# Totals of picks ahead of a group's logits, places of two parts moved forward, the rest of the routing in pieces between expert steps

**Profiler page.** The page is one execution under the profiler, slowest core; times in us unless marked ns, Lnnn a source line. Parts: engine busy times, 40 slices in busy tenths (PEclk is TensorE's granted clock), DMA queues, the critical chain, the costliest instruction groups (busy, mean ns, idle before and its releaser), DMA issues.

```text
span 2704.6 us, 42083 instructions
## 1 busy us (share of the span) xinstructions
PE 2105.2 (78%) x6300; PEld 1058.1 (39%) x6301; DVE 2098.3 (78%) x5514; ACT 719.2 (27%) x1950; POOL 1851.9 (68%) x1938
## 2 busy tenths in 40 slices
PE   1767767767777777766999999999999996679993
PEld 1633333333444444432222222222222222569992
DVE  8978887776677677668888888888888888876765
ACT  8611111000000000004333333333333333744440
POOL 1667777777777777766777777777777775067445
PEclk9967787877889898967999999999999999559996
DMA  4233333354444444335333333333333334347765
GB/s 117 92 93 102 103 101 101 105 144 127 133 145 145 145 145 145 105 102 161 105 105 105 105 105 104 105 104 105 105 105 105 105 105 146 109 136 236 216 195 171
DMA packets 189306, 337.36 MB, mean 125 GB/s; under 512 B 40165, under 2 KB 129447, under 8 KB 189223
## 3 DMA queue, kind: packets, MB, share of 16 engines
q0 software_dynamic: 89280, 243.91, 30.9%
q1 hardware_dynamic: 99943, 92.55, 10.7%
HBM read 273.02 MB, written 63.30 MB: 124 GB/s over the span
## 4 chain that ended last, share of the span: by engine, by line
POOL 39%; issue 18%; DMA 18%; PE 11%; DVE 3%; ACT 3%; ACTq 2%; POOLq 1%; DVEq 0%
POOL ring L523 33%; DMA ring<-h_rows,stage 9%; DMA ring<-xw_rows,stage 8%; PE ps L1442 7%; POOL expert_rows L570 4%; POOL rows L581 2%; PE ps L1553 2%; PE ps L1563 2%; ACTq L673 2%; ACT stage L667 1%; ACT ring L686 1%; PE ps L1541 0%; DVE rows L1109 0%; ACTq L667 0%; DVE rows L1141 0%
## 5 line engine op out<-in xcount | busy, mean ns | idle before, releaser
L1442 PE MATMUL ps<-ring,onehot 128*128 x3712 | 1669.8, 565 | 414.0 <-ACTq L688 240.0
L985 DVE TENSOR_TENSOR rows<-rows,ps 128x257 f32 (+1 forms) x1856 | 1030.0, 555 | 463.3 <-PE ps L1442 424.3
L1442 PEld LDWEIGHTS ps<-ring,onehot 128*128 128x128 f32 x3712 | 668.6, 211 | 1404.0 <-issue 1374.1
L523 POOL DMA_INDIRECT ring<-xw_rows,stage x832 | 800.7, 962 | 263.5 <-issue 228.3
L523 POOL DMA_INDIRECT ring<-h_rows,stage x832 | 791.1, 951 | 258.4 <-issue 227.6
L971 DVE TENSOR_SCALAR onehot<-iota_row,erow,nblk 128x128 f32<-128x128 f32 x1872 | 684.7, 366 | 2.4 <-issue 2.0
L686 ACT ACTIVATE ring<-ring 128x256 f32<-128x256 f32 x832 | 346.5, 417 | 653.6 <-DMA ring<-h_rows,stage 653.5
L667 ACT COPY stage<-idx_i 128x8 int32 (+1 forms) x208 | 40.8, 197 | 931.4 <-DMA ring<-xw_rows,stage 541.8
L570 POOL DMA_INDIRECT expert_rows<-rows,idx_i x98 | 100.5, 1026 | 123.5 <-DVEq L1251 94.3
L852 DVE TENSOR_TENSOR big<-big 128x256 f32<-128x256 f32 x448 | 177.0, 436 | 3.7
L581 POOL DMA_INDIRECT rows<-expert_results,idx_i x91 | 89.5, 983 | 95.4 <-DMA expert_results<-ring 55.2
(11 more groups left out here) (169 smaller groups left out, 1107.8 us busy)
## 6 DMA issues: line engine op xcount, KB each, us to landing
expert_rows<-zeros SPq DMA_DIRECT2D x17, 896.0 KB, 4.5
ring<-expert_rows SPq DMA_DIRECT2D x119, 128.0 KB, 2.6
expert_results<-ring SPq DMA_DIRECT2D x119, 128.0 KB
ring<-xw_rows,stage POOLq DMA_INDIRECT x832, 2.8
ring<-h_rows,stage POOLq DMA_INDIRECT x832, 2.7
xw_rows<-rows SPq DMA_DIRECT2D x7, 896.0 KB, 4.1
h_rows<-rows SPq DMA_DIRECT2D x7, 896.0 KB, 4.2
rows<-in_x SPq DMA_DIRECT2D x6, 896.0 KB, 11.1
```

The source lines that it names most:

```text
L523: pool.indirect_dma_start(ring[:, (slot + 1) % TURN, 0:D], None, table, bass.IndirectOffsetOnAxis(ap=stage[:, h, c:c + 1], axis=0))\
L985: v.tensor_tensor(row, row, bank[(GROUP * h + c) % ACC_BUFS][:, 0:width], ALU.add).then_inc(added, 1)
L1442: mm(bank[s % ACC_BUFS][:, 0:width], onehot[:, h, c, :], ring[:, ds(chunks[c] % TURN, 1), 0:width].rearrange("p a d -> p (a d)"), start=Tr ...
```

**Timings so far.**

| | before |
|---|---|
| median of 3 runs | 2705.53 us (2703.8 to 2707.12) |
| the profiled execution | 2707.65 us, span 2704.6 us |
| mean granted TensorE clock | 0.886 |
| TensorE busy | 2105.2 us (78%) |
| VectorE busy | 2098.3 us (78%) |
| GpSimd busy | 1851.9 us (68%) |
| ScalarE busy | 719.2 us (27%) |
| share of the chain that ended last, GpSimd | 39% |

**Reference program.**

```python
x = x + gnn(layernorm(x), edge_index, W_root, W_neigh, b)   # mean over neighbours, relu, squared differences, tanh
tokens = layernorm(x)
probs = softmax(tokens @ router_w.T)
rw, re = top_k(probs, 2)
rw = rw / maximum(rw.sum(-1, keepdims=True), 1e-12)
combine = zeros((N, 8)).at[arange(N)[:, None], re].set(rw)
out = tokens
for e in range(8):
    h = gelu(tokens @ w1[e] + b1[e], approximate=False)
    out = out + combine[:, e:e + 1] * (h @ w2[e] + b2[e])
x = x + out
```

**Modification.** The places of the first part are computed within `norm(4)`, those of the second right behind the loop over groups and ahead of the first expert step, and TensorE sums the counts before it computes a group's logits. The rest of the routing (the second part's table, the shares of the last two groups, counts, places and table of the third part) is cut at each `yield` into pieces, one after each expert step; TensorE sums the third part's counts after step 20 instead of step 3. The second part's sums go to another bank, and TensorE's second `first_layer` waits until they are read. In the diff, lines that begin with # say which function or engine the lines below belong to.

```diff
-LATE_AT = (0, 1, 2, 4, 5)
-TOTALS_AT = 3
+TOTALS_AT = 20
...
         def pick_sums(j):
-            both = bank[(2, 4, 5)[j]]
+            both = bank[(2, 3, 5)[j]]
...
             def norm(g):
...
                 v.tensor_tensor(own, own, xg[g % 2], ALU.add).then_inc(x1_ready, 1)
+                if g - 3 in part_of_last:
+                    for _ in place_picks(part_of_last[g - 3]):
+                        pass
                 dve.wait_ge(x1_ready, g + 1)
...
             # shares(g): now a generator
                 share_link(v.tensor_tensor(ex, ex, wide(col7(4)), ALU.mult), g)
                 v.sem_inc(tail_turn, 1)
+                yield
                 for j in range(TBLK):
                     last = v.max(top8[:, j, :], ex[:, j, :])
                 share_link(last, g)
                 v.sem_inc(tail_turn, 1)
+                yield
                 for j in range(TBLK):
                     last = v.max_index(idx8[:, j, :], top8[:, j, :], ex[:, j, :])
+                    if j == TBLK // 2:
+                        yield
                 share_link(last, g)
+                yield
...
             # place_picks(j): now a generator
                 step(v.tensor_copy(c8[:, 1, 0:N_EXP], c8_i[:, :]))
+                yield
...
+                yield
                 for e in range(N_EXP):
                     last = v.tensor_tensor_scan(scan[:, e, :], mask[:, e, :], mask[:, e, :], c8[:, 3, e:e + 1],
                                                 ALU.add, ALU.max)
+                    if e % 3 == 2:
+                        yield
                 step(last)
+                yield
                 step(v.tensor_tensor(scan, scan, mask, ALU.mult))
+                yield
                 step(v.tensor_reduce(pick_pos[:, columns], scan.rearrange("p e c -> p c e"), AX.X, ALU.add))
                 step(v.tensor_scalar(places[:, columns], pick_pos[:, columns], -1.0, None, ALU.add))
                 v.sem_inc(places_ready, 1)
+                yield
...
             # the loop over groups
                 scale(g)
                 if counted is not None:
-                    place_picks(counted)
-                    chunk_table(counted)
+                    for _ in chunk_table(counted):
+                        pass
                     counted = None
...
             v.tensor_scalar(twice[:, :], rstd[:, :], 1.0, None, ALU.add).then_inc(twice_ready, 1)
-
-            def late_routing(m):
-                if m == LATE_AT[0]:
-                    less_peak(TGRP - 1)
-                    place_picks(PARTS - 2)
-                if m == LATE_AT[1]:
-                    chunk_table(PARTS - 2)
-                    shares(TGRP - 2)
-                if m == LATE_AT[2]:
-                    shares(TGRP - 1)
-                    count_picks(PARTS - 1)
-                if m == LATE_AT[3]:
-                    place_picks(PARTS - 1)
-                if m == LATE_AT[4]:
-                    chunk_table(PARTS - 1)
+            for _ in place_picks(counted):
+                pass
+            less_peak(TGRP - 1)
+
+            def late_routing():
+                yield from chunk_table(PARTS - 2)
+                yield from shares(TGRP - 2)
+                yield from shares(TGRP - 1)
+                yield from count_picks(PARTS - 1)
+                assert late_steps[0] < TOTALS_AT
+                while late_steps[0] <= TOTALS_AT:
+                    yield
+                yield from place_picks(PARTS - 1)
+                yield from chunk_table(PARTS - 1)
...
+            late, late_steps = late_routing(), [0]
             for m in range(EXP_CHUNKS + 3):
...
                 expert_turn(m, e)
-                late_routing(m)
+                late_steps[0] = m
+                next(late, None)
...
             # TensorE
             for g in range(TGRP):
                 transpose_x2(g, g == 0)
-                route(g, g == 0)
                 if g - 1 in PART_FROM[1:]:
                     total_picks(PART_FROM.index(g - 1) - 1)
+                route(g, g == 0)
...
             # first_layer(m)
                 pe.wait_ge(xcT_ready, m + 1)
+                if m == 1:
+                    pe.wait_ge(places_ready, PARTS - 1)
```

More of the change, by code:

```diff
@@ L1146, in diffs @@
                 v.scalar_tensor_tensor(own, own, -2.0, group_of(rows, g, D), ALU.mult, ALU.add).then_inc(u_ready, 1)
+            part_of_last = {PART_FROM[j + 1] - 1: j for j in range(PARTS)}
             norm_link = chain(norm_step, NORM_STEPS)
@@ L1264, in chunk_table @@
                 v.sem_inc(ct_ready, 1)
-            part_of_last = {PART_FROM[j + 1] - 1: j for j in range(PARTS)}
+                yield
             step(v.memset(exp_row[:, EXP_CHUNKS:EXP_CHUNKS + EXP_LOAD], 0))
@@ L1286, in _ @@
                 if g >= 2:
-                    shares(g - 2)
+                    for _ in shares(g - 2):
+                        pass
                     counted = part_of_last.get(g - 2)
                     if counted is not None:
-                        count_picks(counted)
+                        for _ in count_picks(counted):
+                            pass
             dve.wait_ge(coef_ready, TGRP)
             v.tensor_scalar(twice[:, :], rstd[:, :], 1.0, None, ALU.add).then_inc(twice_ready, 1)
-            def late_routing(m):
-                if m == LATE_AT[0]:
-                    less_peak(TGRP - 1)
-                    place_picks(PARTS - 2)
-                if m == LATE_AT[1]:
-                    chunk_table(PARTS - 2)
-                    shares(TGRP - 2)
-                if m == LATE_AT[2]:
-                    shares(TGRP - 1)
-                    count_picks(PARTS - 1)
-                if m == LATE_AT[3]:
-                    place_picks(PARTS - 1)
-                if m == LATE_AT[4]:
-                    chunk_table(PARTS - 1)
+            for _ in place_picks(counted):
+                pass
+            less_peak(TGRP - 1)
[6 more added lines that the diff above has]
+                while late_steps[0] <= TOTALS_AT:
+                    yield
+                yield from place_picks(PARTS - 1)
+                yield from chunk_table(PARTS - 1)
             def expert_turn(m, e):
```

**Forecast.** Expert steps and GpSimd's queue were taken to tie at step 61. Its fetches end about 3.5 us earlier, the restart costs perhaps 0.5 us: 2705.5 - 3 = 2702.5 us, range 2697 to 2707.

**Effect.** New time over old: 0.9981, so close to no change.

| | before | changed |
|---|---|---|
| median of 18 runs | 2707.54 us (2703.8 to 2710.89) | 2702.03 us (2697.55 to 2704.82) |
| ratio to before, 95% interval | | 0.9981 (0.9975 to 0.9988) |
| the profiled execution | 2707.65 us, span 2704.6 us | 2701.84 us, span 2698.4 us |
| mean granted TensorE clock | 0.886 | 0.890 |

The change is worth 0.19%, about 5 us. In the two profiles the spans differ by 6.2 us; 0.8 us of that lies ahead of the change, where the passes over the edges ended at 2283.00 instead of 2283.79 us.

A forecast was written before the change was run, and what follows sets the result against it.

The forecast's parts named there:

- Before, the expert steps and GpSimd's queue tie at step 61.: From about 2400 us two chains run side by side, meeting at step 61, where VectorE waits 0.35 us for fetches.
- The second part's sends start at 2402 us, 8.4 us earlier.: Groups end on VectorE at 2396.16, plus 0.8 us for totals and 4.7 us of work; before, GpSimd began at 2410.42.
- The steps run 13 us ahead.: Expert steps begin 2 us earlier, without 4 to 6 us lumps on VectorE; 13 us ahead from the sixth on.
- GpSimd waits for turn 27, the third part starts at 2462 us instead of 2465.58.: GpSimd, free at 2457, waits 5 us for the last places; fetches for step 61 end about 3.5 us earlier.
- The remaining lead is lost in waits ahead of groups 0 and 1.: Steps 13 us ahead stand for the other 9 us in waits before groups 0 and 1.
- The restart behind the waits costs perhaps 0.5 us.: Restarting the expert steps after the waits before groups 0 and 1 costs perhaps 0.5 us.
- The low clock returns in the new waits: Low clock for most of first ten steps and in new waits; turn 27 at 2467, 2710 us; slower: chance 0.10.
- The small pieces let the steps run ahead.: First expert steps no longer held up by 4 to 6 us VectorE lumps; counted within the 13 us lead.

**Why the prediction was right, and what it mis-sized.**

The prediction had 2702.5 us, a gain of 3 us; measured were 2702.03 us and a gain of 0.19%, about 5 us of 2705. That the absolute time is so close is partly chance, since the kernel before took 2707.54 us over 18 runs and not the 2705.53 us from which the prediction counted.

**The main cause.** The gain comes from moving the second part's places ahead of the first expert turn (a turn is VectorE's share of one expert step). It is measured on the stage behind the edge passes, one profile each: 420.8 us before, 415.4 us with the change. With these places alone put back behind that turn the stage took 420.0 us and the kernel 0.9992 of the time before (0.9983 to 1.0001), so nothing certain was left. With them kept forward but the rest of the routing again in whole pieces, early in the steps, the stage took 415.4 us and the kernel 0.9970 (0.9958 to 0.9982), so nothing was lost. The steps' lead alone does not pay: with the places put back the steps were 10.5 us ahead of the kernel before at the end of turn 27, and the stage was 0.8 us shorter; with the places forward and whole pieces they were only 5.0 us ahead, and it was 5.4 us shorter.

The earlier places take work off the steps and let GpSimd start the second part's sends 9.9 us earlier. What sets how much of this reaches the end of the changed kernel is GpSimd's queue: sends of the third part, then fetches, then the adding at step 61, where VectorE adds the second group's results and waits for them. When the third part's counts were summed after step 26 instead of 20, its sends started 13.2 us later, counted from the start of the stage, and the stage was 13.7 us longer; summed after step 18, 2.2 us earlier and 2.1 us shorter. From the adding at step 61 to the end it was 163.6 us before and 163.7 us with the change.

Two parts of the change are less well separated. With the first part's places alone put back the stage was 2.3 us longer, but the time, 0.9984 (0.9975 to 0.9993), cannot be told from that of the whole change. The totals ahead of a group's logits were not put back alone; the trace speaks for them, as VectorE read the totals at 2395.84 us and the logits that would have come first ran to 2401.82 us.

Point by point:

- *Before, the expert steps and GpSimd's queue tie at step 61.* Right. There VectorE waited only 0.35 us for the fetches. With the large pieces kept and the places and totals forward both chains gained, and step 61 came at 251.8 us of the stage against 257.2 before, with no wait.
- *The second part's sends start at 2402 us, 8.4 us earlier.* They started at 2400.54. VectorE had ended the groups 2.9 us earlier than assumed (2393.27 for 2396.16), then waited 2.38 us for the totals, for which the prediction had 0.8 us.
- *The steps run 13 us ahead.* 14.9 us at the end of turn 27 (2458.15 for 2473.07 us), 0.8 us of it from edge passes that ended earlier in this profile. This estimate is the main term that was mis-sized. The pace that the prediction gave the steps, 1.97 us each, was a little short too: 14 matmuls at 143 in 20 us make 1.96, and the 34 turns from 27 to 61 of the kernel before took 67.6 us, 1.99 each.
- *GpSimd waits for turn 27, the third part starts at 2462 us instead of 2465.58.* Right in kind, an idle of 3.93 us where 5 was expected; but the start was 2459.18 us, 6.4 us earlier instead of 3.5. Of the 2.8 us between 2462 and 2459.18, 1.9 are the greater lead of the steps, with those 0.8 us of the edge passes in it, and 0.6 come from the step pace, which put the end of turn 27 before at 2473.7 instead of 2473.07.
- *The remaining lead is lost in waits ahead of groups 0 and 1.* Right. VectorE waited 4.85 and 2.62 us there. The lead fell from 14.9 us at turn 27 to 6.3 us at the adding of step 61. With the two addings three and five steps later, nothing else changed, the kernel took 2690.9 us, 0.9945 (0.9930 to 0.9960) of the time before, the stage was 14.8 us shorter than before, and TensorE was busy throughout from 2500 to 2540 us.
- *The restart behind the waits costs perhaps 0.5 us.* No cost showed: the stretch from step 61 to the end was as long as before (163.7 against 163.6 us). Together with the earlier start of the third part this is why the gain was about 5 us and not 3.
- *The low clock returns in the new waits* (named as the way to the other side). It did, behind the first wait and without a price at the end: after 3.46 us of idle on TensorE the granted clock was 0.61 and 0.54 in the next two stretches of 4 us, near the lower of its two levels, 1.2 of 2.4 GHz, and eight matmuls took 2.05 us instead of 1.06. But VectorE then still waited 2.62 us for the next fetches, so the slow steps set nothing; behind that second wait the clock was 1.00. Nor did turn 27 come at 2467 us, as on that way, but at 2458.15, with a granted clock of 0.81 from 2400 to 2420 us where it had been 0.50. The Trainium skill, "TensorE: Matmul & The Clock Gate", section "What's actually happening", has an idle TensorE at the half rate, 1.2 GHz. The trace agrees: in the kernel that summed the third part's counts after step 26 TensorE did no matmul from 2520 to 2528 us, and the granted clock was 0.50 there; in the steady steps it was 1.00.
- *The small pieces let the steps run ahead.* They do: from 2400 to 2420 us TensorE did 114 matmuls with them, 66 with whole pieces (in a profile whose stage began 2.6 us earlier), 39 before. But the end did not get this lead, and a place so late as turn 27 costs GpSimd 3.93 us. The prediction put the two together in one sum and did not say which part of the change would pay. Only the runs show that.

The length of a fetch row is not the time until its data is there: in the kernel before, the last fetch for step 61 shows a length of 0.95 us from 2536.96 us, but VectorE was released at 2541.03. The Trainium skill, "Perfetto Trace Analysis", section "DMA Instruction — SWDGE (GPSIMD)", says that the row of a DMA issued from GpSimd ends when the descriptors have been made and not when the data has moved. The trace agrees, 3.1 us lie between the row's end and the release.

**What to carry to other kernels.**

Where an engine serves two kinds of transfers from one queue in order, the start of the first kind sets the arrival of the second: find the step that waits for the last one, and count back from it. A lead that is won in front of such a step is lost there, and shows as a wait; here the lead was kept when the adding that waits was put three and five steps later (0.9945 of the time before, against 0.9981). And work cut into small pieces so as not to hold up a pipeline must still be finished when its consumer asks for it: here GpSimd stood idle 3.93 us for the last piece.

**What the runs showed of the hardware.**

- An idle of 3.46 us on TensorE was followed by a granted clock of 0.61 and 0.54 in the next two stretches of 4 us, idle times of 1.59 and 1.01 us in the same kernel were followed by 1.00. In the kernel that summed the third part's counts after step 26 VectorE waited 15.69 us, until 2527.49 us; the granted clock was 0.50 from 2528 to 2532, 0.61 from 2532 to 2536 and 1.00 from 2536 to 2540 us.
- The length of the idle time alone did not decide it. An idle of 2.67 us on TensorE in that kernel was followed by a granted clock of 0.60 and eight matmuls in 2.05 us, one of 2.92 us in the kernel with the second part's places put back by 1.00 and 1.13 us.
- Eight profiles, one each of kernels that are the same up to the end of the edge passes, ended these between 2279.9 and 2283.8 us. That is as much as most differences measured here, so a change of 0.2% is read from the stage that it touches, and timed in many runs.
